# Counts read in four pieces and source buckets in three generations: a graph network on one Trainium2 core

## The chip, the core and the metric

The kernel runs on one core of a Trainium2 chip. Its engines are PE (TensorE, matrix products), DVE (VectorE), ACT (ScalarE), POOL (GpSimd) and SP (SyncE, which here only issues DMAs); 16 DMA engines move data. The metric is the device time of one execution in microseconds, the median of three runs.

## The reference

Four graph layers over 6250 nodes of 64 features and 200000 edges, sorted by destination. Each adds its result to `x`; `h` is the rectified layer norm of `x`:

```
x += relu(segment_sum(H_all[src, rel] * a, dst))       # layer 0: messages by relation, a from edge_attr_64
g  = relu(segment_sum(h[src], dst));  x += segment_sum(g[src], dst)          # layer 1: 2 aggregates
x += four GCN convolutions of h over the same edges, with 64x128 / 128x64 weights   # layer 2: 4 aggregates
v_e = segment_sum(edge_attr_48, src) / max(count, 1)                         # layer 3: sums by SOURCE
x += MLP(concat[h, v_e, u])
```

## The kernel before

**Count loop (200 to 2230 us).** Destination nodes are taken in 391 groups of 16. For each group PE builds the message sums of layer 0 and, by products of one-hot columns, a 128 x 784 table of how often each source occurs. ACT casts it to fp8 and stores it to `adjacency` in DRAM (`store_counts`): 128 rows, each with an even and an odd half (side) of 400 bytes. ACT waits for that store to land before it writes the next table into the same buffer. In the same loop DVE ranks the edges of one block (4096 edges) per 8 groups within their source bucket (a bucket is 128 source nodes, there are 49), so that each edge gets a row number in `l3_sorted`. After the last block of a generation `stay` and `leave` empty the running counts `l3_held` and keep them in `l3_first`.

**Aggregates (2320 to 4006 us).** An aggregate is `x16` (node features in two 16-bit parts) times `adjacency`, 13 times 32 groups. SP loads each such group's even half and odd half (1600 KB each) into two buffers; a buffer is loaded again when PE has multiplied from it (`half_mm`, `half_in0`, `half_in1`). DVE copies the product out, PE adds the two parts (`finalize`), ACT puts the sums into `G`. Aggregates 0 and 1 are layer 1, 2 to 5 layer 2; a dense layer stands behind aggregates 2 and 4.

**Edges of layer 3.** POOL scatters the edges of each block, 32 indirect DMAs of 128 rows of 292 bytes, to their bucket's rows in `l3_sorted`. Before that ACT and DVE pack the block: the 48 fp32 features become three bf16 parts (`split_high`, `split_middle`, `split_low`, three *steps* a block, with `split_less` on DVE between them), into one of three `rows16` buffers. `split_high` of a block waits until POOL has scattered the block three before it. Two blocks are scattered early; 47 (46 whole ones and a rest of 27 DMAs) remain for POOL's loop at line 738. The steps are laid into *slots* by the function `step_slot`: 26 slots in each of the six aggregates (two for each of its 13 products), 156 in all, and one for each bucket of the stage behind them. `AGG_STEPS` of them lie in the aggregates.

**Generations.** Behind the aggregates each bucket (tile) is summed: SP loads its rows, DVE and ACT compare their keys with 128 node numbers, PE multiplies (`node_sums`), DVE adds up (`node_out`). The first generation holds the blocks before `FIRST`, 30 rows of 128 for each bucket, so that this can begin while POOL still scatters the later blocks into a second region of 6 x 128 rows. The second generation waits for all scatters, adds its sums to the first's and runs the MLP beside it, a block for each four tiles.

Of the kernel before, what the change touches and what calls it, by code (L numbers as in the profile page):

```python
# [7 lines left out]
D = 64  # L8
# [22 lines left out]
GN = 16  # L31
# [4 lines left out]
HG = 32  # L36
# [9 lines left out]
NSB = E // SB  # L46
REST_K = (E - NSB * SB) // P
# [3 lines left out]
GENS = 2  # L51
CAPC = (30, 6)
CAP = [c * P for c in CAPC]
FIRST = 42
# [5 lines left out]
AGG_STEPS = 120  # L60
# [5 lines left out]
HW = HI * GN // 4  # L66
# [9 lines left out]
assert 0 < REST_TAIL < P and REST_K < SB_K and NSB == NG // TG and NSB % 3 == 0 and CAP[0] < FRONT and EARLY < FIRST < NSB  # L76
# [34 lines left out]
def build(nc, A, out):  # L111
# [3 lines left out]
    with ctx:  # L115
# [123 lines left out]
        digits = work[0:1, at:at + WORDS * PACK]  # L239
        packed = work[0:1, at + WORDS * PACK:at + WORDS * (PACK + 1)].bitcast(i32)  # L240
# [22 lines left out]
        assert AGG_STEPS % 3 == 0 and len(step_at) == split_steps and FIRST <= AGG_STEPS // 3 + EARLY  # L263
# [7 lines left out]
        l3_held, l3_first = sb("l3_held", [P, NBK], f16), sb("l3_first", [P, NBK], f16)  # L271
        stay, leave = sb("stay", [P, NSB + 1]), sb("leave", [P, NSB + 1])
# [15 lines left out]
        starts = sb("starts", [1, 4 * P], i32)  # L288
# [9 lines left out]
        count_words = ld_all[:, at:at + 2 * HW]  # L298
        count_stage = count_words.bitcast(f8)
        at += 2 * HW  # L300
# [18 lines left out]
        half_words = [t[:, 0:HG * HW] for t in (ld_all[:, NT * D:2 * NT * D], rel_and_z[:, :])]  # L319
        a_half = [t.bitcast(f8).rearrange("p (g f) -> p g f", g=HG) for t in half_words]  # L320
# [13 lines left out]
        SETUP = {"padded": 1, "h_ready": 2, "v_sd_ready": 3, "idx_cast": 4, "dst_ready": 7, "chunks_ready": 8, "verdict_ready": 9, "flag1_ready": 10}  # L334
# [59 lines left out]
        def _(sp):  # L394
# [40 lines left out]
            sp.dma_start(starts[:], starts_dram.rearrange("(a n) -> a n", a=1)).then_inc(s("starts_moved"), 16)  # L435
# [127 lines left out]
            for a in range(6):  # L563
# [8 lines left out]
                with sp.If(flag2):  # L572
                    def half(at, side, used):

                        n = min(HG, NG - at * HG)
                        words, blocks = n * HW, -(-n // TG)
# [4 lines left out]
                    coming = [(m, side, 2 * (NH * a + m) + side + 1) for m in range(0 if a == 0 else 1, NH) for side in range(2)]  # L581
                    if a < 5:
                        coming += [(0, side, 2 * NH * (a + 1) + side + 1) for side in range(2)]
                    for at, side, used in coming:
                        half(at, side, used)
                with sp.Else():
                    sp.dma_start(node_rows(x_table), U[:]).then_inc(s("x_table_stored"), 16)
                    sp.wait_ge(s("x_table_stored"), 16 * (a + 1))
                    n = 0
                    for t in sums(a + 1):  # L590
                        n += zero_table(sp, t, D, s("agg_zeroed"))
                    sp.wait_ge(s("agg_zeroed"), 16 * n * (a + 1))
                    sp.sem_inc(s("table_ready"), 1)
                    load_sums(a + 1)
# [9 lines left out]
            with sp.If(flag2):  # L604
                sp.wait_ge(s("half_mm"), 2 * NH * 6 + 2)
                for gen in range(GENS):
                    whole = (FIRST, NSB)[gen] - EARLY
                    for q in range(3):
                        last = gen and (NSB - EARLY) % 3 == q
                        sp.wait_ge(s(f"l3_moved{q}"), 16 * SB_K * (len(range(q, whole, 3)) + (q < EARLY)) + (16 * REST_DMAS if last else 0))  # L610
                    for t in range(NBK):
# [3 lines left out]
                        at = FRONT + gen * NBK * CAP[0] + t * CAP[gen]  # L615
                        sp.dma_start(sorted_in[n % 3][:, 0:CAPC[gen], :],
                                     l3_sorted[at:at + CAP[gen], :].rearrange("(p k) w -> p k w", k=CAPC[gen])).then_inc(s(f"sorted_in{n % 3}"), 16)
                        if gen and t % BT == 3 and t >= 2 * BT + 3:
                            store_out(t // BT - 2)
# [133 lines left out]
        def _(act):  # L753
# [39 lines left out]
            def store_counts(b, q):  # L793
                g = b * TG + q

# [6 lines left out]
                act.copy(count_stage[:, w0:GW], b1[:, 0:GW - w0], saturate=False)  # L802
# [5 lines left out]
                act.dma_start(adjacency_row[:, bass.ds(b, 1), q, :, :], count_words.rearrange("p (a o f) -> p a o f", a=1, o=2)).then_inc(s("counts_stored"), 16)  # L808
# [178 lines left out]
            with act.If(flag2):  # L987
# [11 lines left out]
                act.wait_ge(s("node_hot"), NBK + 1)  # L999
# [21 lines left out]
        def _(v):  # L1021
# [19 lines left out]
            v.memset(l3_first[:], 0)  # L1041
# [3 lines left out]
            v.memset(stay[:, FIRST - 1:FIRST], 0)  # L1045
            v.memset(leave[:, FIRST - 1:FIRST], 1.0)
# [121 lines left out]
            link(v.tensor_scalar(l3_pos[:, 0:FIRST * SB_K], l3_bucket[:, 0:FIRST * SB_K], float(CAP[0]), None, ALU.mult))  # L1168
# [944 lines left out]
```

## Time and profile before

| | |
|---|---|
| median of 3 runs | 4442.24 us (4441.61 to 4444.57) |
| profiled execution: its time, its span | 4443.71 us, 4442.0 us |
| busy in the span: PE, DVE, ACT, POOL | 66%, 61%, 34%, 69% |
| mean granted TensorE clock | 0.837 of full speed |
| read from and written to DRAM | 453.58 MB, 192.06 MB |

The span runs from the first instruction to the last. Busy shares are means over stages that differ; a wait is told by the instruction that ended it. POOL's busy time is the time in which it makes up a DMA, not that in which the DMA moves data.

### The profile page before, as it was taken

Reading aid. Unit: us, or ns where it says so; the run is one execution under the profiler, and the core shown is the slowest. Engines: PE = TensorE matmul, PEld = TensorE weight load, DVE = VectorE, ACT = ScalarE, POOL = GpSimd, SP = SyncE. Lnnn points to the kernel's source line nnn. Section 1 sums busy time; section 2 is a strip of 40 time slices with the busy share of each in tenths; the row PEclk is TensorE's granted clock in tenths of the full one; section 3 lists DMA queues with packets and bytes.
Section 4 is the critical chain, followed back from the end, with each engine's and each line's share of the span. In section 5 each row is a group of like instructions: output and inputs, shape, how many; then the busy total and the mean of one; then the engine's idle time right before and its main releaser. Section 6 shows DMA issues by size and latency. Waiting matters only on the chain.

```text
span 4442.0 us, 78060 instructions
## 1 busy us (share of the span) xinstructions
PE 2917.6 (66%) x18243; PEld 1666.8 (38%) x18244; DVE 2719.6 (61%) x9781; ACT 1518.2 (34%) x3741; POOL 3060.2 (69%) x3186
## 2 busy tenths in 40 slices
PE   4477777777777777777807676185685775672556
PEld 2144444444444444444403333032332333331544
DVE  5488888898988889888852221511413213218878
ACT  2234444444444444434412221122122121133881
POOL 2277777777777777777777777777567776577650
PEclk8699998898998999989858888597597885885779
DMA  5554444444444444444327766286086670673664
GB/s 180 155 128 104 109 103 101 108 105 103 106 110 100 104 109 108 102 105 109 72 89 235 241 207 219 68 267 200 20 266 201 208 254 26 207 227 134 236 216 116
DMA packets 599825, 650.57 MB, mean 146 GB/s; under 512 B 422854, under 2 KB 435892, under 8 KB 593429
## 3 DMA queue, kind: packets, MB, share of 16 engines
q1 hardware_dynamic: 382453, 463.07, 34.0%
q0 software_dynamic: 100064, 110.65, 12.2%
q10 hardware_dynamic: 117184, 75.50, 5.8%
q8 instruction: 41, 0.67, 0.1%
q14 instruction: 83, 0.68, 0.1%
HBM read 453.58 MB, written 192.06 MB: 145 GB/s over the span
## 4 chain that ended last, share of the span: by engine, by line
POOL 26%; issue 10%; DVE 6%; PE 5%; DMA 3%; ACT 1%; DVEq 0%; POOLq 0%; ACTq 0%; SPq 0%
POOL l_sorted L738 25%; POOL l_sorted L720 1%; DVE hid_T L1681 1%; DMA ld_all<-l_sorted 1%; PE bank L2066 1%; PE bank L1998 1%; PE bank L2004 1%; PE bank L1948 1%; DMA rel_and_z<-adjacency 1%; DVE hid_T L1684 0%; ACT work L947 0%; DVE G L1549 0%; DMA rel_and_z<-l_sorted 0%; DVE G L1585 0%; PE bank L2038 0%
## 5 line engine op out<-in xcount | busy, mean ns | idle before, releaser
L738 POOL DMA_INDIRECT l_sorted<-arena,l_pos x1499 | 1466.2, 978 | 585.3 <-issue 454.6
L712 POOL DMA_INDIRECT ld_all<-rel_table,rel_and_z x1564 | 1493.5, 955 | 507.4 <-issue 409.6
L1860 PE MATMUL bank<-hid_T 128*128 128x400 f16 x2346 | 852.4, 364 | 494.6 <-DVE arena L1404 415.6
L1861 PE MATMUL bank<-hid_T 128*128 128x384 f16 x2346 | 835.3, 356 | 0.0
L1395 DVE TENSOR_SCALAR hid_T<-count_key,hid_T 128x400 f16<-128x400 int16 x2346 | 624.5, 334 | 17.0 <-PE bank L1865 10.6
L1948 PE MATMUL bank<-ld_all 128*128 128x512 fp8e4 (+1 forms) x1950 | 465.2, 401 | 186.4 <-DMA ld_all<-adjacency 113.2
L801 ACT CAST ld_all<-bank 128x400 fp8e4<-128x400 f32 x391 | 192.3, 492 | 1072.6 <-DMA adjacency<-ld_all 798.0
L1860 PEld LDWEIGHTS bank<-hid_T 128*128 x2346 | 240.0, 102 | 733.6 <-issue 579.6
L1948 PE MATMUL bank<-rel_and_z,ld_all 128*128 128x512 fp8e4 (+1 forms) x1872 | 417.5, 382 | 92.4 <-DMA rel_and_z<-adjacency 92.3
L1865 PE MATMUL bank<-ld_all,arena 128*32 x4692 | 428.7, 233 | 0.0
L1865 PEld LDWEIGHTS bank<-ld_all,arena 128*32 128x32 f32 x4692 | 319.7, 113 | 172.1 <-issue 127.9
L1369 DVE TENSOR_SCALAR hid_T<-io,arena 128x256 f16<-128x256 f16 x1564 | 360.3, 304 | 0.1
L1321 DVE COPY accT<-bank 128x512 f32<-128x512 f32 (+1 forms) x78 | 51.2, 656 | 503.8 <-PE bank L1948 503.8
L1948 PEld LDWEIGHTS bank<-ld_all 128*128 128x128 f16 x1950 | 194.7, 106 | 433.1 <-issue 270.0
L1948 PEld LDWEIGHTS bank<-rel_and_z,ld_all 128*128 128x128 f16 x1872 | 179.4, 101 | 326.4 <-issue 147.8
L1861 PEld LDWEIGHTS bank<-hid_T 128*128 x2346 | 241.9, 103 | 136.0 <-issue 52.1
L916 ACT COPY G<-bank 128x256 f32<-128x256 f32 (+1 forms) x78 | 27.9, 358 | 623.8 <-PE bank L1957 622.2
L2066 PE MATMUL bank<-ld_all,hid_T 128*128 128x145 bf16 x1188 | 117.3, 270 | 185.3 <-ACT hid_T L997 87.9
L804 ACT ACTIVATE ld_all<-bank,minus_max 128x400 f16<-128x400 f32 x391 | 238.2, 609 | 0.0
L805 ACT ACTIVATE ld_all<-bank,minus_max 128x384 f16<-128x384 f32 x391 | 231.1, 591 | 0.0
L802 ACT CAST ld_all<-bank 128x384 fp8e4<-128x384 f32 x391 | 189.6, 485 | 0.0
L1272 DVE TENSOR_TENSOR src_f<-src_f,bank 128x512 f32<-128x512 f32 x96 | 60.2, 682 | 211.4 <-ACT arena L858 211.3
(309 smaller groups left out, 4233.6 us busy)
## 6 DMA issues: line engine op xcount, KB each, us to landing
ld_all<-adjacency SPq DMA_DIRECT2D x72, 1600.0 KB
rel_and_z<-adjacency SPq DMA_DIRECT2D x72, 1600.0 KB, 9.5
l_sorted<-zeros SPq DMA_DIRECT2D x151, 424.0 KB
arena<-in_edge_attr SPq DMA_DIRECT2D x195, 256.0 KB
adjacency<-ld_all ACTq DMA_DIRECT2D x391, 100.0 KB
ld_all<-l_sorted SPq DMA_DIRECT2D x33, 1095.0 KB, 6.6
rel_table<-ld_all SPq DMA_DIRECT2D x49, 520.0 KB, 3.6
ld_all<-rel_table,rel_and_z POOLq DMA_INDIRECT x1564
```

Source lines behind the costliest of these rows:

```text
L712: pool.indirect_dma_start(ring[:, c % RING, 0:TW], None, rel_table, bass.IndirectOffsetOnAxis(ap=rel_i[:, c:c + 1], axis=0)).then_inc(s(f" ...
L738: pool.indirect_dma_start(l3_sorted, bass.IndirectOffsetOnAxis(ap=l3_pos[0:parts, n * SB_K + k:n * SB_K + k + 1], axis=0), rows16[q][0:par ...
L801: act.copy(count_stage[:, 0:w0], b0[:, 0:w0], saturate=False)
L802: act.copy(count_stage[:, w0:GW], b1[:, 0:GW - w0], saturate=False)
L804: act.activation(over_junk[:, 0:w0], b0[:, 0:w0], ACT.Relu, bias=minus_max[:], accum_out=over[:, bass.ds(g * 2, 1)])
L805: act.activation(over_junk[:, w0:GW], b1[:, 0:GW - w0], ACT.Relu, bias=minus_max[:], accum_out=over[:, bass.ds(g * 2 + 1, 1)]).then_inc(s( ...
L1369: v.tensor_scalar(lo_ring[:, q * K + k, :], io256[:], lo_in[:, k0 + k:k0 + k + 1], None, ALU.is_equal)
L1395: v.tensor_scalar(pair_hot[q % 2][:, k, :], count_key[:], pair_in[q % 2][:, k:k + 1], None, ALU.is_equal)
L1860: pe.matmul(b0[:, 0:w0], low[:, 0:P], pair_hot[q % 2][:, k, 0:w0], start=k == 0, stop=k == CG - 1)
L1861: pe.matmul(b1[:, 0:GW - w0], low[:, P:2 * P], pair_hot[q % 2][:, k, 0:GW - w0], start=k == 0, stop=k == CG - 1)
L1865: ins = pe.matmul(half_sums[q // 4][:, q % 4 * TW:(q % 4 + 1) * TW], weights[q % 2][:, k, :], ring[:, bass.ds((first64 + k) % RING, 1), 1: ...
L1948: ins = pe.matmul(bank[slot][:, 0:n * GN].rearrange("p (g d) -> p g d", d=GN), x16[:, t, :], a_half[side][:, 0:n, t // 2 * GN:(t // 2 + 1) ...
```

## The change

Two things are changed together.

The count tables are cut into four pieces in place of two halves: each side into 13 and 12 (or 11) source tiles, 208 bytes a row (the last piece is padded). A group of 32 now has four buffers of 832 KB, in the same SBUF space, each with its own semaphore, and each piece of a partition is contiguous in DRAM. `store_counts` so writes four runs of 208 bytes a row and not two of 400.

The source buckets get three generations: blocks before 36 with 26 rows of 128 a bucket, 8 blocks with 7, the rest with 4. 102 steps (34 blocks) lie in the aggregates, 25 in the tiles of the first generation, 8 in those of the second. The third one adds to the sums and carries the MLP. The edits at the semaphores and at `starts` only save semaphores and space.

```diff
+GEN_END = (36, 44, NSB + 1)
-GENS = 2
-CAPC = (30, 6)
+GENS = 3
+CAPC = (26, 7, 4)
-FIRST = 42
-AGG_STEPS = 120
+AGG_STEPS = 102
+STAGE_STEPS = (25, 8)
-HW = HI * GN // 4
+QT = -(-HI // 2)
+QW = QT * GN // 4
+PIECE_TILES = [(side, u0, min(u0 + QT, HI - side)) for side in range(2) for u0 in (0, QT)]
...
-            return 2 * NH * 6 + (step - AGG_STEPS) * NBK // (split_steps - AGG_STEPS)
+            step, slot = step - AGG_STEPS, 2 * NH * 6
+            for n in STAGE_STEPS:
+                if step < n:
+                    return slot + step * NBK // n
+                step, slot = step - n, slot + NBK
...
-                        sp.wait_ge(s("half_mm"), used)
-                        sp.dma_start(half_words[side][:, 0:words].rearrange("p (b f) -> p b f", b=blocks),
-                                     adjacency_block[:, at * (HG // TG):at * (HG // TG) + blocks, side, 0:words // blocks]).then_inc(s(f"half_in{side}"), 16)
+                        sp.wait_ge(s("piece_mm"), used)
+                        sp.dma_start(piece_words[i][:, 0:words], adjacency_piece[:, at, i, 0:words]).then_inc(s(f"piece_in{i}"), 16)
...
-                act.dma_start(adjacency_row[:, bass.ds(b, 1), q, :, :], count_words.rearrange("p (a o f) -> p a o f", a=1, o=2)).then_inc(s("counts_stored"), 16)
+                act.dma_start(adjacency_row[:, m, c, q, :, :], count_words.rearrange("p (a o f) -> p a o f", a=1, o=4)).then_inc(s("counts_stored"), 16)
...
-                        link(v.scalar_tensor_tensor(l3_first[:], held_out, leave[:, bass.ds(n, 1)], l3_first[:], ALU.mult, ALU.add))
+                        for g in range(GENS - 1):
+                            past = v.scalar_tensor_tensor(l3_past[:, g, :], held_out, leave[:, g, bass.ds(n, 1)], l3_past[:, g, :], ALU.mult, ALU.add)
+                        link(past)
...
-                        for side in range(2):
-                            pe.wait_ge(s(f"half_in{side}"), loads)
-                            if side == 0:
+                        for i, (side, u0, u1) in enumerate(PIECE_TILES):
+                            pe.wait_ge(s(f"piece_in{i}"), loads)
+                            if i == 0:
                                 pe.wait_ge(s("acc_read"), m + 1)
...
-                for t in range(NBK):
-                    node_sums(0, t)
-                for t in range(NBK):
-                    node_sums(1, NBK + t)
+                for n in range((GENS - 1) * NBK):
+                    node_sums(n // NBK, n)
+                for t in range(NBK):
+                    node_sums(GENS - 1, (GENS - 1) * NBK + t)
```

How ACT's work stands at the start of the first generation's stage, before: L995 and L997 are the comparisons of one tile, L857 and L858 a `split_middle`, L881 and L886 a `split_low` and the load of a later block, L870 begins a `split_high`.

```order
L995 ACTIVATE hid_T<-io,node_key 128x128 x9
L997 ACTIVATE hid_T<-hid_T,ones 128x1152
L857 CAST bank<-src_f 128x512 x3
L858 COPY arena<-src_f 128x32x48
L995 ACTIVATE hid_T<-io,node_key 128x128 x9
L997 ACTIVATE hid_T<-hid_T,ones 128x1152
L995 ACTIVATE hid_T<-io,node_key 128x128 x9
L997 ACTIVATE hid_T<-hid_T,ones 128x1152
L995 ACTIVATE hid_T<-io,node_key 128x128 x9
L997 ACTIVATE hid_T<-hid_T,ones 128x1152
L881 COPY arena<-src_f 128x32x48
L886 DMA src_f<-in_edge_attr 128x1536
```

The same place in the changed program, where the lines are six higher (L1001 and L1003 are the comparisons, L887 and L892 the `split_low`, L876 begins the next `split_high`):

```order
L1001 ACTIVATE hid_T<-io,node_key 128x128 x9
L1003 ACTIVATE hid_T<-hid_T,ones 128x1152
L863 CAST bank<-src_f 128x512 x3
L864 COPY arena<-src_f 128x32x48
L1001 ACTIVATE hid_T<-io,node_key 128x128 x9
L1003 ACTIVATE hid_T<-hid_T,ones 128x1152
L887 COPY arena<-src_f 128x32x48
L892 DMA src_f<-in_edge_attr 128x1536
L1001 ACTIVATE hid_T<-io,node_key 128x128 x9
L1003 ACTIVATE hid_T<-hid_T,ones 128x1152
L1001 ACTIVATE hid_T<-io,node_key 128x128 x9
L1003 ACTIVATE hid_T<-hid_T,ones 128x1152
```

The first block of the stage is packed in the second tile and not in the fourth, and the next step follows two tiles later.

DVE at the end of a block in the count loop, before: the running counts are read out of PSUM twice (L1426, L1427), and L1434 writes the row numbers.

```order
L1426 REGISTER_ALU
L1426 TENSOR_SCALAR l_held<-bank,stay 128x49
L1427 REGISTER_ALU
L1427 SCALAR_TENSOR_TENSOR l_first<-bank,leave,l_first 128x49
L98 REGISTER_ALU
L1434 ISA
L1434 TENSOR_TENSOR l_pos<-l_pos,l_rank 128x32
```

And in the changed program, where L1437 stands for L1427 and L1445 for L1434:

```order
L1435 REGISTER_ALU
L1435 TENSOR_SCALAR l_held<-bank,stay 128x49
L1437 REGISTER_ALU
L1437 SCALAR_TENSOR_TENSOR l_past<-bank,leave,l_past 128x49
L1437 ISA
L1437 SCALAR_TENSOR_TENSOR l_past<-bank,leave,l_past 128x49
L101 REGISTER_ALU
L1445 ISA
L1445 TENSOR_TENSOR l_pos<-l_pos,l_rank 128x32
```

A second accumulate stands between the two, one for each generation but the last.

## Rows read from the trace of the kernel before

**Rows 1.** Page, part 5: line, engine, op, count; busy, mean ns; idle before.

```profile
L738 POOL DMA_INDIRECT l_sorted<-arena,l_pos x1499 | 1466.2, 978 | 585.3 <-issue 454.6
```

**Rows 2.** Timeline of POOL, line 738: start us, duration us; idle before, its releaser.

```profile
2283.10 0.96 POOL L738 DMA_INDIRECT l_sorted<-arena,l_pos  x1 [0.30 <-issue]
...
3229.53 0.96 POOL L738 DMA_INDIRECT l_sorted<-arena,l_pos  x1 [44.13 <-ACT arena L881]
...
3799.84 0.96 POOL L738 DMA_INDIRECT l_sorted<-arena,l_pos  x1 [36.70 <-ACT arena L881]
...
4143.60 0.97 POOL L738 DMA_INDIRECT l_sorted<-arena,l_pos  x1 [14.83 <-ACT arena L881]
...
4300.06 0.97 POOL L738 DMA_INDIRECT l_sorted<-arena,l_pos  x1 [13.14 <-ACT arena L881]
...
4333.40 0.90 POOL L738 DMA_INDIRECT l_sorted<-arena,l_pos  x1 [0.30 <-issue]
```

**Rows 3.** Waits of ACT, 2300 to 4442 us: total us, times, longest.

```profile
ACT arena L870 <- DMA l_sorted<-arena,l_pos: 261.2, 15, 28.1
```

**Rows 4.** Timeline of ACT at the end of aggregate 2.

```profile
3104.35 0.33 ACT L870 CAST arena<-l_key 128x32 bf16<-128x32 f16 x1 [26.52 <-DMA l_sorted<-arena,l_pos]
3104.48 1.72 ACT L857 CAST bank<-dst_f 128x512 f32<-128x512 bf16 x3
3106.13 1.47 ACT L858 COPY arena<-dst_f 128x1536 bf16<-128x1536 bf16 x1
```

**Rows 5.** Timeline of PE: start of aggregate 0, aggregate 3, start of aggregate 4.

```profile
2343.60 6.96 PE L1948 MATMUL bank<-ld_all 128*128 128x512 fp8e4 x25 [12.19 <-DVEq L1306]
...
3226.18 5.55 PE L1948 MATMUL bank<-ld_all 128*128 128x512 fp8e4 x25 [1.49 <-DMA ld_all<-adjacency]
...
3290.31 5.55 PE L1948 MATMUL bank<-ld_all 128*128 128x512 fp8e4 x25 [2.62 <-DMA ld_all<-adjacency]
...
3386.01 5.55 PE L1948 MATMUL bank<-ld_all 128*128 128x512 fp8e4 x25 [2.71 <-DMA ld_all<-adjacency]
...
3413.08 0.69 PE L1957 MATMUL bank<-work,accT 128*128 128x64 f32 x2 [5.73 <-DVE accT L1321]
...
3457.54 2.72 PE L1948 MATMUL bank<-ld_all 128*128 128x512 fp8e4 x6 [12.39 <-DVEq L1306]
```

**Rows 6.** Waits of PE in aggregate 3, 3224 to 3413 us.

```profile
PE bank L1948 <- DMA ld_all<-adjacency: 27.9, 11, 3.5
PE bank L1948 <- DMA rel_and_z<-adjacency: 8.0, 6, 3.1
```

**Rows 7.** Windows: length, busy PE, PEld, DVE, ACT, POOL; clock, DMA share, GB/s.

```profile
3224.00:3413.00 189.00, 147.45 (x688) 70.38 (x685) 32.58 (x53) 50.20 (x73) 139.59 (x145) 0.91 0.81 255
4063.00:4300.00 237.00, 125.99 (x1290) 117.84 (x1290) 192.46 (x1075) 204.97 (x478) 143.65 (x148) 0.75 0.68 230
```

**Rows 8.** Chain that ended last: first generation's start; four tiles of the second.

```profile
4006.34 1.41 ACT arena L858
...
4063.37 2.17 DVE hid_T L1681 x13
...
4399.45 0.95 DVE hid_T L1684
...
4406.93 0.95 DVE hid_T L1684
```

**Rows 9.** Waits in the count loop, 1000 to 1400 us (78 groups).

```profile
ACT ld_all L801 <- DMA adjacency<-ld_all: 162.1, 66, 4.4
...
ACT ld_all L801 <- PE bank L1865: 51.0, 12, 5.8
...
PE bank L1860 <- ACT ld_all L805: 8.7, 2, 4.4
```

**Rows 10.** Timeline of DVE at the end of a block of the count loop.

```profile
1204.18 0.26 DVE L1427 SCALAR_TENSOR_TENSOR l_first<-bank,leave,l_first 128x49 f16<-128x49 f32 x1
```

**Rows 11.** DMA queues, 1000 to 1400 us: packets, MB, share of 16 engines.

```profile
q10 hardware_dynamic: 20944, 7.89, 7.6%
```

More of the change, by code:

```diff
@@ L239, in build @@
         digits = work[0:1, at:at + WORDS * PACK]
+        starts = digits.bitcast(i32)
         packed = work[0:1, at + WORDS * PACK:at + WORDS * (PACK + 1)].bitcast(i32)
@@ L259, in step_slot @@
                 return step * (2 * NH * 6) // AGG_STEPS
-            return 2 * NH * 6 + (step - AGG_STEPS) * NBK // (split_steps - AGG_STEPS)
+            step, slot = step - AGG_STEPS, 2 * NH * 6
[3 more added lines that the diff above has]
+                step, slot = step - n, slot + NBK
         step_at = {step_slot(step): step for step in range(split_steps)}
-        assert AGG_STEPS % 3 == 0 and len(step_at) == split_steps and FIRST <= AGG_STEPS // 3 + EARLY
+        assert AGG_STEPS % 3 == 0 and len(step_at) == split_steps == AGG_STEPS + sum(STAGE_STEPS) and len(STAGE_STEPS) == GENS - 1
+        assert all(GEN_END[g] <= (AGG_STEPS + sum(STAGE_STEPS[0:g])) // 3 + EARLY for g in range(GENS - 1))
         n_cols = (NSB + 1) * SB_K
@@ L318, in build @@
         x16 = ld_all[:, 0:SRC_T * P // 2].bitcast(f16).rearrange("p (t f) -> p t f", t=SRC_T)
-        half_words = [t[:, 0:HG * HW] for t in (ld_all[:, NT * D:2 * NT * D], rel_and_z[:, :])]
-        a_half = [t.bitcast(f8).rearrange("p (g f) -> p g f", g=HG) for t in half_words]
+        piece_words = [t[:, i * HG * QW:(i + 1) * HG * QW] for t in (ld_all[:, NT * D:2 * NT * D], rel_and_z[:, :]) for i in range(2)]
+        a_piece = [t.bitcast(f8).rearrange("p (g f) -> p g f", g=HG) for t in piece_words]
         SORTED_W = CAPC[0] * WL // 2
@@ L604, in _ @@
             with sp.If(flag2):
-                sp.wait_ge(s("half_mm"), 2 * NH * 6 + 2)
+                sp.wait_ge(s("piece_mm"), 4 * NH * 6 + 4)
                 for gen in range(GENS):
-                    whole = (FIRST, NSB)[gen] - EARLY
+                    whole = min(GEN_END[gen], NSB) - EARLY
                     for q in range(3):
-                        last = gen and (NSB - EARLY) % 3 == q
+                        last = gen == GENS - 1 and (NSB - EARLY) % 3 == q
                         sp.wait_ge(s(f"l3_moved{q}"), 16 * SB_K * (len(range(q, whole, 3)) + (q < EARLY)) + (16 * REST_DMAS if last else 0))
@@ L998, in _ @@
                     split_step(2 * NH * 6 + t, (0, 1, 2))
-                act.wait_ge(s("node_hot"), NBK + 1)
+                for t in range((GENS - 2) * NBK):
+                    split_step(2 * NH * 6 + NBK + t, (0, 1, 2))
+                act.wait_ge(s("node_hot"), (GENS - 1) * NBK + 1)
                 for t in range(NBK):
@@ L1044, in _ @@
             link(v.memset(eps[:], EPS))
[L1045 to L1046 removed]
+            for g in range(GENS - 1):
+                v.memset(stay[:, GEN_END[g] - 1:GEN_END[g]], 0)
+                v.memset(leave[:, g, GEN_END[g] - 1:GEN_END[g]], 1.0)
             v.memset(s12[:, SRC_T:NT, :], 0)
@@ L1167, in _ @@
             link(v.tensor_scalar(l3_bucket, low_f, 1.0 / P, None, ALU.mult))
-            link(v.tensor_scalar(l3_pos[:, 0:FIRST * SB_K], l3_bucket[:, 0:FIRST * SB_K], float(CAP[0]), None, ALU.mult))
-            link(v.tensor_scalar(l3_pos[:, FIRST * SB_K:n_cols], l3_bucket[:, FIRST * SB_K:n_cols], float(CAP[1]), float(NBK * CAP[0]), ALU.mult, ALU.add))
+            for g in range(GENS):
+                of_gen = slice(((0,) + GEN_END)[g] * SB_K, GEN_END[g] * SB_K)
+                link(v.tensor_scalar(l3_pos[:, of_gen], l3_bucket[:, of_gen], float(CAP[g]), float(NBK * sum(CAP[0:g])), ALU.mult, ALU.add))
             v.wait_ge(s("setup_mm"), 2)
@@ L2068, in node_sums @@
                     ins.then_inc(s("node_mm"), 1)
+                for n in range((GENS - 1) * NBK):
+                    node_sums(n // NBK, n)
                 for t in range(NBK):
-                    node_sums(0, t)
-                for t in range(NBK):
-                    node_sums(1, NBK + t)
+                    node_sums(GENS - 1, (GENS - 1) * NBK + t)
                     b = t // BT - 1
```

107 lines of the change are left out of this document (54 added, 53 removed).

## The prediction

> **What bounds the kernel now.** I read the page first, for the most expensive line of the second half, then that line's own timeline, then who waits for it, and last the stages that the edits touch.
>
> The page's largest group is the scatter of sorted edge rows, POOL line 738, 1499 times: 1466.2 us busy, 585.3 us idle before it, of which 454.6 us is its own issue time [rows 1]. One scatter so takes (1466.2 + 454.6)/1499 = 1.281 us, a block of 32 takes 41.0 us, and the idle time that is left, 585.3 − 454.6 = 130.7 us, is real waiting. The timeline says where: POOL starts this loop at 2283.1 us and issues its last scatter at 4333.4, and in between it waits 44.1 us and 36.7 us for a packed block (both times just after a dense layer), and 49.9 us in four waits between 4128 and 4300, in the stage of the first generation [rows 2]. 2283.1 + 1920.8 + 130.7 = 4334.6: POOL's queue sets the time of the whole second half. After its last scatter 4442.0 − 4334.3 = 107.7 us are left.
>
> The aggregates are held by POOL and not the other way round: ACT waits 261.2 us in 15 places for a scatter to free its buffer before it packs the next block [rows 3], the last of them in aggregate 2 for 26.5 us [rows 4]. So the question is not how fast an aggregate is, but whether POOL waits less.
>
> **POOL's waits after the change.** The scatters stay 1499, so 1920.8 us stay. I number blocks as POOL's loop does, 0 to 46; each has three packing steps, and block j's first packing step waits until block j − 3 is scattered.
>
> The two waits behind the dense layers stay, if POOL holds the aggregates as now. In both programs the last hold before a dense layer falls on the same half group (slots 76, and 127 or 126) and the next block is ready on slot 79 or 130, two blocks (82 us) later for POOL. Now the hold in aggregate 2 ends at 3104.4 us and the next scatter starts at 3229.5, 125 us, less 82 is 43 against 44.1 measured. I keep 80.8 us for the pair.
>
> The four waits of the first generation go. Now 15 steps are spread over 49 tiles of (237/49 =) 4.84 us [rows 7]: a block every 9.8 tiles, 47 us or more, against POOL's 41.0. After, 25 steps: a block every 5.9 tiles. A tile gets 4 hot columns and 4 matmuls less, and the stage 10 steps more of about 3.5 us on ACT [rows 4], whose busy time goes from 205.0 to about 240 us in 49 tiles, 4.9 us each. I take 5.3 us a tile (bounds 4.8 and 5.6, the last if the steps simply add 0.7 us): 31 us a block, less than POOL's 41.0, so ACT waits for POOL there and POOL for nobody. The hand-over: POOL ends block 33 at 2283.1 + 34 × 41.0 + 80.8 = 3758, which releases the end of the aggregates; the first generation starts 57 us later (4006.3 to 4063.4 now [rows 8]), and block 36 is packed in its second tile, at about 3835, when POOL needs it at 3840. Block 45 must be packed by 4209 and block 46 by 4250; the second generation starts once block 41 is out, at 3840 + 246 = 4086 plus some tiles, 4112, with tiles that I take at 2.1 us (the third-generation tiles now take 7.48 us for four, MLP included [rows 8]), which puts block 46 at about 4190. Its 49 tiles end at 4215, 70 us ahead of POOL's last scatter at 4285. So the added generation lies beside POOL, at no cost; without that cover it would cost its 103 us.
>
> Gain: 130.7 − 80.8 = **49.9 us**.
>
> **The pieces.** They decide whether POOL still holds the aggregates. A free-running group of aggregate 3 takes (3386.0 − 3226.2)/10 = 16.0 us [rows 5]; PE waits (27.9 + 8.0)/12 = 3.0 us in each for counts [rows 6], so 13.0 without. Four pieces are reloaded 3 us apart and not after half a group, so most of the wait should go. The DMA engines bound it: 255 GB/s at a share of 0.81 [rows 7] is 315 at 1.0; an estimate of what is left beside the scatters (128 rows of 292 B in 1.281 us) and edge loads (768 KB in 41.0 us) is 267 GB/s, and four pieces of 832 KB (4% more than two halves of 1600) then take 12.8 us. I take 13.3 us a group (bounds 12.8, and 16.0 if nothing is gained).
>
> POOL holds the aggregates as long as three sums hold. Before the first dense layer: PE starts at 2343.6, two gaps between aggregates at 44.5 us (3413.1 to 3457.5 [rows 5]), 38 groups, against 17 blocks from 2283.1: 2432.6 + 38g ≤ 2980, g ≤ 14.4. Aggregates 3 and 4: 23.5g + 44.5 ≤ 9 × 41.0, g ≤ 13.8. Aggregate 5: 11.5g ≤ 4 × 41.0, g ≤ 14.3. At 13.3 all three hold, and the pieces give nothing beyond that.
>
> The Trainium skill (DMA: Bandwidth & Descriptors, Rules for kernel authors) speaks against the cut: at least 1 MiB per DMA, and a piece is below that where a half was above. Rows here show neither size at full rate; by that rule g stays near 16, the third rival's time.
>
> **The count loop before.** Each of its 49 blocks gets a second accumulate on DVE, in the chain at the block's end for which PE waits; one takes 0.26 us [rows 10], so at most 12.7 us, at least nothing; I take **+10**. Every store of counts becomes 512 packets of 208 B in place of 256 of 400. One packet now costs 0.076 × 16 × 400 us/20944 = 23.2 ns [rows 11], 16 on each DMA engine, 0.37 us. If the price goes by bytes nothing is added, if by packets 0.37 us; I take 0.2. ACT waits for 66 of 78 landings, yet it also waits 51.0/78 = 0.65 us a group for PE, and PE nearly never for it [rows 9], so that slack covers 0.2 us; **+5** for its unevenness. Five further zero fills of 424 KB stand ahead of the loop in SP's queue: at the 255 GB/s of [rows 7] 8 us if nothing else ran beside them; I take 0, since the loop begins with gathers and compares that don't wait for them.
>
> **The tail.** The last generation compares 4 columns a tile and not 6: 0.95 us becomes at least 0.63. Four tiles and one MLP block take 7.48 us [rows 8] in a ring PE–ACT–PE–ACT–PE–DVE with one such compare in it: 12 × 0.32 = **−4 us**. If DVE's whole load were the limit it would be −16; nothing if the compare doesn't shrink.
>
> Sum: 4442.0 − 49.9 + 10 + 5 − 4 = 4403 for the span. The profiled execution took 1.7 us more than its span and 1.5 more than the median of the runs, so **4404 us**.
>
> **Rivals.** *The store binds.* Place: ACT in the count loop. Speaks for it: 66 of 78 copies wait on a landing. Against: PE waits for ACT twice in 78 groups. From a landing 0.65 us later on, every 0.1 us more costs 391 × 0.1 = 39 us; slower than before from 0.77 us. At 0.9 us: 4404 − 5 + 98 = 4497. The Trainium skill (DMA: Bandwidth & Descriptors, Specifications) puts a read-modify-write on transfers below 512 B. Both sizes are below it, so by that rule a packet's price, not its bytes, counts: 0.37 us, still inside the slack.
>
> *The generations don't feed POOL.* The first generation's tile would have to take 6.7 us, or the second's twice 2.1, before POOL waits again; for it speaks that ACT is 86% busy there now, against it that POOL's own pace gives it slack. It costs 20 to 40 us: about 4430.
>
> *The pieces do nothing*, because the DMA engines are busy anyway: at g = 16.0 the three sums fail by 61, 52 and 20 us: 4537; at 15.0, 4463. For it: a share of 0.81 already. Against: the stretches where PE waits are those in which one half has just been released.
>
> **How the numbers follow.** Forecast 0.62 (4380 to 4430 on its own: both bounds of the front and the tail), store 0.10, generations 0.15, pieces 0.13. The range reaches to 4475, into the third rival as far as g = 15.2, and leaves out most of the store and the worst of the pieces, 0.13, and 0.06 below 4378. Of 0.2% (8.9 us), about what a measurement of this kernel can tell from no change: faster 0.61 + 0.08 + 0.02 = 0.71, same 0.10, slower 0.19.
>
> **What would show it.** Right: in the first generation POOL has no wait over 2 us; two waits near 44 and 37 us stay, behind the dense layers; ACT's hold for scatters moves into the first generation; PE waits less than 1.5 us a group for counts in the first groups of aggregate 3; the second generation ends well before the last scatter; the tail is near 104 us. Wrong: a POOL start later than 2310 (front), a wait of POOL inside aggregates 1 or 4 (pieces), new waits after block 36 (generations).

## The result, and the profile after

The changed kernel takes **4436.52 us** (median of 20 runs, 4421.07 to 4445.39), the kernel before 4444.9 (20 runs, 4440.46 to 4450.63): a ratio of 0.9978, 95% interval 0.9971 to 0.9984. It is faster by 0.2% where 0.9% was forecast. The profiled run of the changed kernel is the shortest of its 20, 4421.07 us with a span of 4419.3; what the longer ones do differently is a question of its own, below.

The page's row of the scatters (line 743 now) answers to [rows 1]:

```profile
L743 POOL DMA_INDIRECT l_sorted<-arena,l_pos x1499 | 1486.2, 991 | 535.6 <-issue 456.3
```

Idle time less issue is 535.6 − 456.3 = 79.3 us of real waiting, where it was 130.7. But the busy time, which the forecast held fixed at 1466.2, is 20.0 us more. The timeline of POOL answers to [rows 2]:

```profile
2285.86 0.97 POOL L743 DMA_INDIRECT l_sorted<-arena,l_pos  x1 [0.31 <-issue]
...
3108.75 0.97 POOL L743 DMA_INDIRECT l_sorted<-arena,l_pos  x1 [42.63 <-ACT arena L887]
...
3597.70 0.96 POOL L743 DMA_INDIRECT l_sorted<-arena,l_pos  x1 [36.71 <-ACT arena L887]
...
4306.47 0.90 POOL L743 DMA_INDIRECT l_sorted<-arena,l_pos  x1 [0.30 <-issue]
```

Only the two waits behind the dense layers are left; the four of the first generation are gone. The loop starts 2.8 us later than before. From the last scatter's end, 4307.4, to the end of the span are 4419.3 − 4307.4 = 111.9 us, where 107.7 were. The span so adds up as

| term | forecast, us | measured in this profile, us |
|---|---|---|
| waits of POOL | −49.9 | 79.3 − 130.7 = −51.4 |
| start of the loop | +15 | +2.8 |
| the 1499 scatters and their issue | 0 | (1486.2 − 1466.2) + (456.3 − 454.6) = +21.7 |
| behind the last scatter | −4 | 111.9 − 107.7 = +4.2 |
| sum | −39 | −22.7 (4419.3 − 4442.0) |

**Where the scatters got longer.** In blocks 36 to 41 a scatter takes 0.97 us. In blocks 42 to 44, while the second generation's 49 tiles run (4107 to 4224 us), it takes 1.14, 1.22 and 1.18 us in the mean, and the blocks 46, 49 and 48 us in place of 41. The timeline of POOL at the start of that stage:

```profile
4115.68 0.97 POOL L743 DMA_INDIRECT l_sorted<-arena,l_pos  x1 [0.30 <-issue]
4116.95 1.62 POOL L743 DMA_INDIRECT l_sorted<-arena,l_pos  x1 [0.30 <-issue]
4118.88 1.29 POOL L743 DMA_INDIRECT l_sorted<-arena,l_pos  x1 [0.30 <-issue]
4120.47 1.28 POOL L743 DMA_INDIRECT l_sorted<-arena,l_pos  x1 [0.30 <-issue]
```

and the timeline of DVE beside it:

```profile
4114.85 1.88 DVE L1282 TENSOR_TENSOR dst_first<-dst_first,bank 128x512 f32<-128x512 f32 x3
4116.65 1.08 DVE L1695 TENSOR_TENSOR hid_T<-io,rel_and_z 128x896 bf16<-128x896 f16 x1
...
4118.24 1.08 DVE L1695 TENSOR_TENSOR hid_T<-io,ld_all 128x896 bf16<-128x896 f16 x1
...
4119.83 1.08 DVE L1695 TENSOR_TENSOR hid_T<-io,ld_all 128x896 bf16<-128x896 f16 x1
```

The scatters that start at 4116.95, 4118.88 and 4120.47 each start inside a compare of line 1695 (the hot columns of seven rows at once), and end 0.84, 0.85 and 0.84 us behind that compare's end (4117.73, 4119.32, 4120.91). The scatter of 4115.68 ended as the compare began and isn't lengthened; it ran beside line 1282, which has one input in a bank of PSUM. Nor are the six scatters that were under way when a compare began: one that starts at 4215.31, with a compare from 4215.67 on, takes 0.97 us. In all 44 scatters after 4080 us are lengthened, by some 20 us together. Before, this wide compare ran only in the last generation, behind POOL's last scatter.

**Where the tail got longer.** Windows of the tail (length, busy time and count of PE, PEld, DVE, ACT, POOL; granted clock, DMA share, GB/s):

```profile
4264.00:4308.00 44.00, 0.00 (x0) 0.00 (x0) 0.00 (x0) 0.00 (x0) 33.00 (x35) 0.50 0.09 29
4308.00:4330.00 22.00, 14.10 (x61) 8.91 (x62) 15.18 (x48) 2.38 (x5) 0.00 (x0) 0.50 0.32 88
4330.00:4350.00 20.00, 15.27 (x76) 8.09 (x75) 15.08 (x49) 4.47 (x8) 0.00 (x0) 0.84 0.35 90
4350.00:4370.00 20.00, 14.78 (x88) 9.84 (x88) 16.91 (x55) 3.87 (x8) 0.00 (x0) 0.90 0.39 101
```

PE stands still while POOL ends its blocks, its granted clock is 0.50 (1.2 of its 2.4 GHz), and through the tail the clock goes up and down, also between two MLP blocks while the work goes on:

```profile
4333.60:4347.30 13.70, 9.40 (x64) 5.76 (x62) 11.40 (x37) 3.25 (x6) 0.00 (x0) 1.00 0.39 101
4347.30:4354.10 6.80, 6.36 (x26) 4.34 (x26) 4.07 (x15) 1.07 (x3) 0.00 (x0) 0.50 0.21 52
```

A matmul of the MLP's second layer, 128x512 in fp32 (two instructions in the trace), takes 1.13 us at the full clock (timeline of PE, this kernel):

```profile
4356.47 1.13 PE L2058 MATMUL bank<-arena,m_w 128*128 128x512 f32 x2 [0.51 <-ACT arena L985]
...
4363.69 1.12 PE L2058 MATMUL bank<-arena,m_w 128*128 128x512 f32 x2 [0.52 <-ACT arena L985]
```

The two stand 7.22 us apart: four tiles and one MLP block in 7.2 us, as forecast (7.48 less 0.3). But not all cycles are like that: 9.98, 7.77, 7.21, 9.03, 7.22, 7.22, 7.22, 9.02, 7.22, 7.21, 7.06 us from the first on. Before, all were 7.48 to 7.67 but the last two.

### The profile page after: what moved, and what is told of

The parts are those of the page before. It is cut to its first block and busy times, and to the rows that moved or that the text cites. A ratio compares the mean times of both kernels' runs of the same rounds, so it can differ in the third digit from the quotient of the medians.

```text
span 4419.3 us, 78774 instructions
## 1 busy us (share of the span) xinstructions
PE 2882.8 (65%) x18292; PEld 1681.0 (38%) x18293; DVE 2759.5 (62%) x9833; ACT 1519.0 (34%) x3741; POOL 3081.3 (70%) x3186
## 5 line engine op out<-in xcount | busy, mean ns | idle before, releaser
L743 POOL DMA_INDIRECT l_sorted<-arena,l_pos x1499 | 1486.2, 991 | 535.6 <-issue 456.3
L1404 DVE TENSOR_SCALAR hid_T<-count_key,hid_T 128x400 f16<-128x400 int16 x2346 | 622.2, 333 | 19.5 <-PE bank L1878 12.9
L1961 PE MATMUL bank<-ld_all 128*128 128x512 fp8e4 (+1 forms) x1950 | 429.9, 380 | 75.5 <-DVEq L1316 72.9
L1961 PE MATMUL bank<-rel_and_z,ld_all 128*128 128x512 fp8e4 (+1 forms) x1872 | 394.3, 367 | 0.7 <-DMA rel_and_z<-adjacency 0.7
L2080 PE MATMUL bank<-ld_all,hid_T 128*128 128x145 bf16 x1217 | 140.7, 292 | 221.9 <-ACT hid_T L1003 92.4
L2080 PEld LDWEIGHTS bank<-ld_all,hid_T 128*128 128x128 bf16 x1217 | 121.1, 129 | 250.8 <-issue 250.6
```

The lines of the kernel that those rows point to most:

```text
L743: pool.indirect_dma_start(l3_sorted, bass.IndirectOffsetOnAxis(ap=l3_pos[0:parts, n * SB_K + k:n * SB_K + k + 1], axis=0), rows16[q][0:par ...
L1404: v.tensor_scalar(pair_hot[q % 2][:, k, :], count_key[:], pair_in[q % 2][:, k:k + 1], None, ALU.is_equal)
L1961: ins = pe.matmul(bank[slot][:, 0:n * GN].rearrange("p (g d) -> p g d", d=GN), x16[:, 2 * u + side, :], a_piece[i][:, 0:n, (u - u0) * GN:( ...
L2080: ins = pe.matmul(bank[n % 3][:, 0:KEY], node_hot[n % 2][:, k, :], sorted_in[n % 3][:, k, 0:KEY], start=k == 0, stop=k == CAPC[gen] - 1)
```

## The experiments

Each kernel was timed beside the kernel before on the same chip; ratios are against that. The labels are used as names.

### Is a longer run longer in the scatters or in the tail?

No edit: the changed kernel again.

> The changed kernel itself, for a second profile: its runs lie between 4421 and 4445 us and the profiled one was the shortest. Theory (lock): the length depends on how the second generation's compares on DVE (1.09 us each, 49 of them) fall against POOL's scatters; in a longer run more than the 44 lengthened scatters (20.8 us in all) of the first profile are lengthened, 30 to 37 us, and POOL's last scatter comes at 4316 to 4323. Rival (tail): POOL's last scatter stays at 4306 to 4308 and the stretch behind it is longer than 111.9 us, by more cycles of 8.7 to 9.0 us in place of 7.2.

Median 4434.84 us (8 runs, 4423.06 to 4445.99), ratio 0.997 (0.9957 to 0.9984), and a profile of 4433.2 us. The scatters' row is nearly that of the first profile, but the tail isn't:

```profile
L743 POOL DMA_INDIRECT l_sorted<-arena,l_pos x1499 | 1488.0, 993 | 536.9 <-issue 456.3
```

```profile
4312.00:4330.00 18.00, 10.11 (x41) 5.43 (x42) 11.78 (x38) 2.34 (x5) 0.00 (x0) 0.50 0.31 85
4330.00:4350.00 20.00, 17.88 (x65) 10.82 (x66) 12.76 (x42) 3.37 (x7) 0.00 (x0) 0.50 0.28 73
4350.00:4370.00 20.00, 17.66 (x70) 11.05 (x71) 13.32 (x44) 3.34 (x6) 0.00 (x0) 0.55 0.29 75
4370.00:4390.00 20.00, 15.31 (x84) 9.61 (x84) 15.87 (x51) 3.34 (x6) 0.00 (x0) 0.83 0.38 98
```

```profile
4336.92 2.08 PE L2058 MATMUL bank<-arena,m_w 128*128 128x512 f32 x2 [0.29 <-ACT arena L985]
...
4346.90 2.08 PE L2058 MATMUL bank<-arena,m_w 128*128 128x512 f32 x2 [0.29 <-ACT arena L985]
```

At a clock of 0.50 the same matmul takes 2.08 us, and the cycle 9.98 (4346.90 − 4336.92); the first four cycles are such. The last scatter ends at 4311.95, 4.6 us later than in the first profile (1.5 of them at the loop's start), and the tail takes 4433.2 − 4311.95 = 121.3 us, 9.4 more. So two thirds of the difference between these two runs is the tail's clock: the rival held, and the wide compare costs about the same in both (21.8 and 20.0 us of busy time).

### The two halves of the change, each alone

`pieces_only` goes back to two generations:

```diff
-GEN_END = (36, 44, NSB + 1)
+GEN_END = (42, NSB + 1)
-GENS = 3
-CAPC = (26, 7, 4)
+GENS = 2
+CAPC = (30, 6)
-AGG_STEPS = 102
-STAGE_STEPS = (25, 8)
+AGG_STEPS = 120
+STAGE_STEPS = (15,)
```

> The four pieces alone, with the two generations, the capacities and the 120 packing steps of the kernel before. My theory: POOL holds the aggregates with halves already, so the pieces give nothing: the waits of 44 and 37 us behind the dense layers stay and the four waits of the first generation (49.9 us) stay; median within 0.2% of before (4440 to 4452 us with the 2.8 us that the changed kernel's loop starts later). Rival (the pieces carry the gain): POOL's waits shrink in the aggregates and the median falls by 10 us or more.

Median 4445.19 us (11 runs) beside 4448.39 for the kernel before on that chip, ratio 0.9996 (0.9987 to 1.0005). POOL's waits (from the table of its waits: total, times, longest):

```profile
POOL l_sorted L743 <- ACT arena L887: 128.7, 6, 44.0
```

All six waits of before are there (130.7 us [rows 1]), so the pieces alone give nothing, as expected.

`generations_only` keeps the changed tables and goes back to halves in the layout, its loads and the matmuls that use them:

```diff
-        adjacency = dram("adjacency", [NH * 4 * P * HG, QW])
+        adjacency = dram("adjacency", [-(-NG // TG) * 2 * P * TG, HW])
...
-                        for i, (side, u0, u1) in enumerate(PIECE_TILES):
-                            pe.wait_ge(s(f"piece_in{i}"), loads)
+                        for side in range(2):
+                            pe.wait_ge(s(f"half_in{side}"), loads)
```

> Three generations, 102 packing steps in the aggregates, but counts in two halves as before. My theory: with a free-running group of 16 us the aggregates no longer deliver blocks at POOL's pace; POOL waits in the aggregates and the median is 4463 to 4537 us, slower than before. Rival (the pieces aren't needed): POOL has only its two waits of some 43 and 37 us, and the median is that of the changed kernel, 4421 to 4445 us.

Median 4532.31 us (5 runs, 4510.4 to 4547.86), ratio 1.0187 (1.0163 to 1.0211).

```profile
POOL l_sorted L743 <- ACT arena L886: 191.9, 15, 70.6
```

POOL waits 191.9 us, 112.6 more than in the changed kernel; the largest are the waits of 63.3 and 70.6 us behind the dense layers, and others of 5 to 20 us stand inside the aggregates. The prediction's rival "the pieces do nothing" priced this at 61 + 52 + 20 = 133 us and 4537. The pieces are needed here, where the packing in the aggregates is thinned out from 120 steps to 102; with 120 steps halves and pieces leave POOL the same waits (`pieces_only`).

### Is it the wide compare that lengthens the scatters?

`column_compare` makes the second generation's hot columns as the first generation's are made, one column per instruction from keys that were cast first:

```diff
-                    if gen == 0:
+                    if gen < GENS - 1:
                         if n >= 2:
-                            v.wait_ge(s("act_hot"), n - 1)
-                        v.tensor_copy(node_keys[q][:], ...
+                            v.wait_ge(s("act_hot"), min(n - 1, NBK))
+                        v.tensor_copy(node_keys[q][:, 0:CAPC[gen]], ...
...
-                        for k in range(CAPC[0] - ACT_HOTS):
+                        for k in range(CAPC[gen] - (ACT_HOTS if gen == 0 else 0)):
```

> The changed kernel, but the second generation's compare is made as in the first generation: the keys are cast, and seven instructions of one column each replace the one instruction over 7 x 128. Theory (lock): a scatter that starts while the wide compare runs waits for its end; single columns don't hold it (the first generation's 17 per tile don't: blocks 36 to 41 take 40.9 us). So the scatters of blocks 42 to 44 fall back to a mean of 0.97 us, POOL's last scatter comes at about 4286 in place of 4306.5, and the time falls by some 20 us against the changed kernel: 4401 for the shortest run, a median of 4401 to 4416. Rival (traffic): the loads of sorted rows and the scatters compete for the DMA engines; then blocks 42 to 44 still take 46 to 49 us and the time stays at 4421 to 4445 us.

Median 4416.09 us (5 runs, 4409.93 to 4424.43), ratio 0.9923 (0.9911 to 0.9936).

```profile
L743 POOL DMA_INDIRECT l_sorted<-arena,l_pos x1499 | 1466.7, 978 | 535.8 <-issue 455.4
```

```profile
4310.00:4330.00 20.00, 17.88 (x66) 10.82 (x66) 12.75 (x41) 3.33 (x6) 0.00 (x0) 0.50 0.27 73
4330.00:4350.00 20.00, 16.72 (x79) 10.81 (x78) 14.04 (x44) 3.33 (x6) 0.00 (x0) 0.67 0.30 82
4350.00:4370.00 20.00, 17.88 (x66) 10.79 (x64) 12.75 (x41) 3.33 (x6) 0.00 (x0) 0.50 0.28 73
```

The busy time is back at 1466.7 us, with the same loads and the same scatters: the traffic rival is out. This profile has an unlucky tail, 131 us at a clock near 0.50, and still ends 10.5 us before that of `after_again`.

Two more kernels part the compare's length from its inputs. `narrow_two_inputs` cuts the changed kernel's compare into seven of the same form:

```diff
-                        v.tensor_tensor(node_hot[q][:, 0:CAPC[gen], :], ...
+                        for k in range(CAPC[gen]):
+                            ins = v.tensor_tensor(node_hot[q][:, k, :], io256[:, 0:P], keys[:, k, :].to_broadcast([P, P]), ALU.is_equal)
```

> The changed kernel, but the second generation compares column by column with the two-input form: seven instructions of 128x128, each with both inputs in SBUF, in place of one of 128x896. Theory (two SBUF inputs hold the scatter): a scatter that meets one of them still waits, for 0.1 to 0.3 us at a time; the mean scatter of blocks 42 to 44 lies between 1.00 and 1.20 us. Rival (only the length of 1.09 us matters): 0.97 us, as with the single-input columns, and the time of that kernel, 4401 to 4424 us.

`wide_one_input` adds to `column_compare` one long instruction with one tensor input:

```diff
+                        if gen:
+                            v.tensor_scalar(node_hot[q][:, 8:15, :], io256[:, 0:P].unsqueeze(1).to_broadcast([P, 7, P]),
+                                            node_keys[q][:, 0:1], None, ALU.is_equal)
```

> The kernel with single-column compares, and behind them in each second-generation tile one more instruction of 128x896 on DVE that has one SBUF tensor as input and a key per row as scalar; its result, in columns that no one reads, is not used. Theory (two SBUF inputs): scatters don't wait for it, the mean of blocks 42 to 44 stays 0.97 us, and POOL's last scatter at 4286 to 4291. Rival (a long DVE instruction of any form holds the scatter): the mean is 1.10 to 1.25 us and the last scatter comes 15 to 25 us later.

Medians 4426.4 us (4 runs; 0.9956, 0.9941 to 0.9971) and 4411.64 (4 runs; 0.9923, 0.9908 to 0.9938). The scatters of the first:

```profile
L743 POOL DMA_INDIRECT l_sorted<-arena,l_pos x1499 | 1472.4, 982 | 536.2 <-issue 456.0
```

It takes 5.7 us more than with single-input columns, and blocks 42 to 44 have means of 1.01, 1.04 and 1.04 us: short instructions of this form hold a scatter too, each for a short time. (Its median is up by more than that: its profile has a tail of 136.6 us, with cycles of 10.19 us at a clock of 0.50.) Of the second, POOL and then DVE, from the timelines:

```profile
4121.55 0.97 POOL L743 DMA_INDIRECT l_sorted<-arena,l_pos  x1 [0.30 <-issue]
4122.82 0.96 POOL L743 DMA_INDIRECT l_sorted<-arena,l_pos  x1 [0.30 <-issue]
```

```profile
4121.51 1.24 DVE L1692 TENSOR_SCALAR hid_T<-io,node_key 128x128 bf16<-128x128 f16 x7
4122.67 0.67 DVE L1695 TENSOR_SCALAR hid_T<-io,node_key 128x896 bf16<-128x896 f16 x1
```

The scatter of 4122.82 starts inside the long instruction and takes 0.96 us. The long one takes 0.67 us and not 1.08, but a scatter held to its end (4123.34) and 0.85 us beyond would have ended at 4124.19; it ended at 4123.78. So what holds the scatters of blocks 42 to 44 is the compare's form, two tensors in SBUF as inputs, and not that it is one long instruction.

The trace of the kernel before has the same hold, beside its dense layers (POOL, then DVE, from the timelines):

```profile
3155.01 1.05 POOL L738 DMA_INDIRECT l_sorted<-arena,l_pos  x1 [0.30 <-issue]
...
3726.43 1.43 POOL L738 DMA_INDIRECT l_sorted<-arena,l_pos  x1 [0.31 <-issue]
```

```profile
3154.80 0.43 DVE L1606 COPY hid_T<-work 128x512 f32 x1 [2.26 <-ACT work L947]
...
3726.33 0.69 DVE L1609 TENSOR_TENSOR work<-work,hid_T 128x512 f32<-128x512 f32 x1 [2.27 <-ACT work L947]
```

Each scatter starts inside the DVE instruction and ends 0.83 or 0.84 us behind its end. Line 1609 has two inputs in SBUF; line 1606, an fp32 copy, has only one and holds its scatter too. Up to 4060 us 133 scatters of that kernel take over 1.0 us, about 13 us more together than at 0.97 each. So the hold was there before the change, and two SBUF inputs aren't the only form that causes it.

### Why is the tail's clock down?

`warm_gap` and `warm_tiles` start from `column_compare` and give PE matmuls whose results aren't used (bank 7 is free there): 220 of them while PE waits for the last block, or three in each third-generation tile.

```diff
+                def warm(count):
+                    for _ in range(count):
+                        pe.matmul(bank[7][:, 0:2 * P], tri16[:], io256[:], start=True, stop=True)
...
+                pe.wait_ge(s("l3_moved0"), 16 * SB_K * (len(range(0, NSB - EARLY, 3)) + 1))
+                pe.sem_inc(s("turn"), 1)
+                warm(220)
                 for t in range(NBK):
                     node_sums(GENS - 1, (GENS - 1) * NBK + t)
+                    warm(3)
```

> The kernel with single-column compares in the second generation, and 220 matmuls of 128x256 (their results are not used) on PE while it waits for the last block: they begin when POOL's block 45 has landed, about 33 us before the last scatter. Theory (clock): the tail is long where PE's granted clock is 0.50: cycles of four tiles of 9.98 us in place of 7.21, because PE has stood still for 70 us before it; with PE busy the tail begins at 1.00, and is 104 to 112 us in place of 131: a median of 4393 to 4405 us. Rival (the tail's own activity decides): the clock falls again in the first cycles; the tail stays over 120 us, and the median at 4410 to 4420.

Median 4413.82 us (5 runs, 4403.22 to 4419.0), ratio 0.9931 (0.9918 to 0.9945).

```profile
4256.73 26.37 PE L2086 MATMUL bank<-io,tri 128*128 128x256 f16 x220 [32.80 <-DMA l_sorted<-arena,l_pos]
...
4293.81 0.64 PE L2080 MATMUL bank<-rel_and_z,hid_T 128*128 128x145 bf16 x4 [10.72 <-DVE hid_T L1695]
```

```profile
4257.00:4285.00 28.00, 26.10 (x220) 22.26 (x218) 0.00 (x0) 0.00 (x0) 21.30 (x23) 0.92 0.10 31
4285.00:4290.00 5.00, 0.00 (x0) 0.00 (x0) 0.00 (x0) 0.00 (x0) 3.69 (x4) 0.51 0.09 30
4290.00:4310.00 20.00, 12.38 (x54) 7.70 (x55) 13.02 (x43) 2.38 (x5) 0.00 (x0) 0.50 0.31 84
4310.00:4330.00 20.00, 14.79 (x79) 8.58 (x78) 16.54 (x53) 4.02 (x7) 0.00 (x0) 0.84 0.37 94
```

PE is busy until 4283.1 us, and its clock is 0.92 in that stretch. Then the 220 matmuls are done, PE stands still for 10.7 us, and the clock is down again before the tail begins; in the tail's first 20 us it is at 0.50. The time is that of `column_compare`, so these matmuls gain nothing. But the kernel doesn't test my theory of the idle time ahead of the tail, since PE wasn't busy up to the tail's start; the next one does.

> The kernel with single-column compares, and three unused matmuls of 128x256 (0.11 us each at the full clock) behind the sums of each third-generation tile, where PE now waits some 0.5 us for DVE or ACT; nothing in the wait ahead of the tail. Theory (clock, from idle time before): the first one to four cycles are of 9.98 us or more, later ones of 7.2 to 7.5: a tail of 108 to 118 us, a median of 4396 to 4410. Rival (clock isn't what sets the cycle): the extra matmuls only lengthen the cycle, by up to 12 x 0.11 to 12 x 0.21 us each; a median of 4425 to 4445.

Median **4392.58 us** (4 runs, 4389.42 to 4395.07) beside 4446.91 for the kernel before, ratio 0.9879 (0.9864 to 0.9894).

```profile
4230.00:4290.00 60.00, 0.00 (x0) 0.00 (x0) 0.00 (x0) 0.00 (x0) 44.81 (x47) 0.50 0.10 29
4290.00:4310.00 20.00, 14.77 (x99) 9.29 (x99) 16.44 (x53) 3.07 (x6) 0.00 (x0) 0.82 0.39 105
4310.00:4330.00 20.00, 17.42 (x124) 11.49 (x125) 17.18 (x56) 4.32 (x8) 0.00 (x0) 1.00 0.41 103
4330.00:4370.00 40.00, 35.06 (x241) 22.00 (x240) 34.78 (x113) 10.00 (x18) 0.00 (x0) 1.00 0.40 100
```

PE stood still for 60 us, and yet from the first MLP block on the cycles take 7.21 or 7.22 us (the last two are shorter); the tail is 4390.8 − 4288.8 = 102.0 us. So my theory of the idle time falls: what PE does in the tail's own tiles sets its clock there. The expectation had still allowed one to four long cycles at the start; there are none.

> Both: the 220 matmuls ahead of the tail and three in each of its tiles. Theory (clock): 1.00 from the first cycle to the last, cycles of 7.2 to 7.5, a tail of 104 to 108 us, a median of 4392 to 4402 us, and runs that lie closer together than the changed kernel's 24 us. Rival: as for the two alone, 4410 to 4445.

Median 4394.33 us (4 runs, 4394.07 to 4395.12), ratio 0.9883 (0.9868 to 0.9898): the same as without the matmuls in the wait, which so do nothing.

> The changed kernel with its wide compare, and both additions on PE: how much of its time is the clock of the tail alone. Theory: POOL's last scatter stays at 4306 to 4312, the tail is 104 to 108 us: a median of 4413 to 4422 us, and the gap to the kernel with both remedies is the lock's 20 us. Rival (the two costs aren't independent): the median stays above 4428.

Median 4417.77 us (5 runs, 4412.88 to 4420.76), ratio 0.9935 (0.9922 to 0.9949); its scatters have 1486.6 us of busy time, its cycles 7.21 or 7.22. The two costs are separate: 0.9935 − 0.9883 is 0.52% or 23 us for the compare.

`third_six` undoes a part of the change instead: the last generation gets its six columns back.

```diff
-CAPC = (26, 7, 4)
+CAPC = (26, 7, 6)
```

> The changed kernel with six hot columns in the third generation in place of four, as the last generation had before the change; nothing else is undone. Theory (the tail's own activity on PE holds its clock): two more matmuls per tile are enough, as before the change: cycles of 7.48 us at a granted clock of 1.00, a tail of 107 to 109 us behind POOL's last scatter at 4306 to 4313, a median of 4415 to 4424 us, 12 to 20 below the changed kernel. Rival (the wait of 70 to 87 us ahead of the tail matters too, which before the change was not there): cycles of 10 us come back at least at the start and the median stays above 4428.

Median 4418.69 us (5 runs, 4417.2 to 4427.69), ratio 0.9945 (0.9931 to 0.9958).

```profile
4320.00:4340.00 20.00, 13.40 (x77) 8.72 (x78) 16.38 (x45) 2.38 (x5) 0.00 (x0) 0.60 0.46 126
4340.00:4360.00 20.00, 14.69 (x105) 9.08 (x102) 19.41 (x54) 5.00 (x9) 0.00 (x0) 1.00 0.55 142
4360.00:4380.00 20.00, 14.89 (x112) 9.70 (x111) 19.21 (x55) 3.67 (x7) 0.00 (x0) 1.00 0.57 144
```

One cycle of 8.19 us, then 7.48 as before the change, and a tail of 4425.9 − 4317.8 = 108.1 us, although PE stood still as long ahead of it as in the changed kernel (90.0 and 86.6 us). The last scatter came later than expected, at 4317.8; this profile is of the longest of the five runs, and its scatters have 1492.4 us of busy time. So it was the smaller last generation that let the clock fall. `third_six` gives DVE and the loads more work as well, but `warm_tiles` adds matmuls alone and has the same effect, which leaves the matmuls, four a tile in place of six, as the cause.

## Why the prediction was wrong

- **POOL's waits: right.** −51.4 us for −49.9, the two waits that stay 42.6 and 36.7 us for 44 and 37, no wait of POOL in the first generation. That the gain needs both halves of the change is shown by the two kernels with one half each.
- **The added generation "lies beside POOL, at no cost": the step that failed.** It does lie beside POOL (4107 to 4224 us; 4112 to 4215 forecast), but it was taken that work beside the scatters leaves the scatters alone, "1499, so 1920.8 us stay". DVE's wide compare holds them: +21.7 us. The rows that I read couldn't price it, since before the change this compare never ran while POOL did, and the first generation's columns, which did, have one tensor input. But the trace of before has the hold, beside the dense layers (133 scatters over 1.0 us, about 13 us of the 1466.2); the prediction used the mean of 978 ns, in which they don't show. None of my rivals had it.
- **"The tail, −4 us": failed in sign.** The full-clock cycle is as forecast, 7.2 us. But the term took PE's clock as given. With a third of the node matmuls taken out of each tile the granted clock falls, and the tail is 4.2 us longer in the shortest run and 13.6 (121.3 − 107.7) in the second profile. It likely also spreads the changed kernel's 20 runs over 24 us: the five of `wide_warm_both`, with the same scatters and the clock up, lie within 8.
- **The front: over-sized.** +15 forecast, +2.8 measured in the first profile and +4.3 in the second (2287.40). The ten profiles of kernels with this front start the loop between 2281.5 and 2289.2 us, so a few us of either sign is all that can be said.
- **The pieces: better than forecast.** A free-running group takes 11.42 us (copies of finished groups at 3160.47 and 3171.88 in aggregate 3), not 13.3, and below my bound of 12.8, which scaled [rows 7] to 315 GB/s: in that stretch the DMA engines moved 356 GB/s at a share of 0.99.

```profile
3149.00:3217.50 68.50, 68.50 (x345) 34.36 (x344) 15.36 (x24) 25.00 (x36) 52.03 (x55) 1.00 0.99 356
```

PE is busy the whole time and no longer waits for counts. The Trainium skill (DMA: Bandwidth & Descriptors, Rules for kernel authors) wants at least 1 MiB per DMA for the most bandwidth; pieces of 832 KB run at this rate, so the measurement decides against the price that the prediction worked out by that rule.
- **The first generation's tile: under-sized, without harm.** From 3820.3 to 4103.8 us 48 tiles pass, 5.9 us each for 5.3 forecast (bound 5.6); a block every 35 us still is less than POOL's 41.0. ACT's hold for scatters so didn't move into this stage but into the second generation (19.5 and 29.6 us there).
- **The rivals.** None of the three is what happened. The second's time (4430) is near the measured one, but its wait doesn't exist: POOL waits nowhere behind block 36. The store didn't bind: from 1000 to 1400 us ACT still waits for PE (34.3 us in 8 places) as well as for landings, and the loop starts only 2.8 us late.

The account of the median: about −51 us of waits, +3 to +4 of front, +22 to +24 of held scatters, +4 to +14 and more of tail. Both costs can be had back: `warm_tiles` keeps the change, compares by columns in the second generation and keeps PE's clock up in the third, and takes 1.2% less than the kernel before and 1.0% less than the changed kernel, by the ratios. Other amounts of matmul work in a tile were not tried.

## What to carry to other kernels

When work is moved beside an engine that sets the pace, its cost isn't only whether it fits in time: look at what it shares with that engine, and compare the pacing engine's mean instruction time before and after, not only its waits, and look in the trace of before at what ran beside its longest instructions. Taking work off PE in a stage that waits on PE can slow the rest of PE's work there; read the granted clock of that stage before counting the gain. A gain that needs two edits together, as here the pieces and the generations, can't be judged from either alone.

## What the runs showed of the hardware

A scatter of POOL that starts while DVE runs an instruction with two SBUF inputs (128x896, 1.08 us) ends 0.85 us behind that instruction's end; one that was under way when it began takes its usual 0.97 us. An fp32 copy with one SBUF input (128x512, 0.43 us) holds a scatter in the same way. What holds nothing here is the compare with one f16 tensor and a key per row (128x896, 0.67 us; the scatter takes 0.96 us) and the addition with one input in PSUM (line 1282, 0.97 us). The Trainium skill (SBUF — State Buffer, Who interferes with whom) states that a DVE instruction with two SBUF inputs contends with a GpSimd instruction that reads SBUF; these rows agree, with 20 to 24 us as its price here. The same section reports a probe in which that form did not stall a DMA of GpSimd's; here, with a scatter whose row numbers lie in SBUF, it does, and the measurement decides.

PE's granted clock fell from 0.92 to 0.51 when PE stood still behind 220 matmuls (`warm_gap`); it fell from 1.00 to 0.50 in the middle of the changed kernel's tail, while PE worked; and it rose to 1.00 in the tail after 60 us of standing still (`warm_tiles`).

Halving the size of the count store's packets (400 to 208 B) didn't leave the price of a packet as it was: 0.102 × 16 × 400 us over 41184 packets is 15.9 ns, for 23.2 before. A store so takes 512 × 15.9/16 = 0.51 us of each DMA engine, +0.14, between my two bounds (by bytes nothing, by packets 0.37). The row, of queues from 1000 to 1400 us (packets, MB, share of 16 engines), answers to [rows 11]:

```profile
q10 hardware_dynamic: 41184, 8.31, 10.2%
```
